# Second expert layer of an f32 transformer kernel: weights stand still in the second product, and the answers are turned back

## Chip, cores and metric

The kernel runs on one core of one Trainium2 chip. The metric is the device time of one execution in microseconds (us), from the first to the last instruction with what lies around them; lower is better.

## What is computed

x has shape 4 x 1024 x 256. Four layers follow one another, each with a layer norm ahead of it and a residual sum behind it: a delta-rule recurrence, an expert layer with ReLU, an attention layer with 16 heads, and a second expert layer with GELU and biases. The change touches only the last:

```python
logits = tokens @ gate_w + gate_b            # 4096 tokens, 8 experts
probs = softmax(logits); expert_idx = argmax(probs)
mask1 = one_hot(expert_idx, 8)
pos = sum(cumsum(mask1, axis=0) * mask1, axis=-1) - 1.0
keep = (pos < 160)                           # 160 places for each expert
dispatch = einsum('nec,nd->ecd', sec_mask, tokens)
h = gelu(einsum('ecd,edf->ecf', dispatch, w1) + b1[:, None, :])
expert_out = einsum('ecf,efd->ecd', h, w2) + b2[:, None, :]
out = einsum('nec,ecd->nd', combine_weights, expert_out)
```

D is 256, F is 1024, and everything is float32.

## The kernel before

The program is one launch with four stages, each a block of five engine programs written out by hand; every engine does its instructions in the order of the code and waits on counting semaphores. `seq_kernel` calls `delta_layer`, `experts`, `attention_layer` and `experts` again. The attention layer routes the tokens of the second expert layer: it writes each kept token's row (256 values, mean, 1/std, gate probability, token number) to its place in a table in HBM, eight experts by 160 places, and loads the first experts' rows and weights. A `Handover` object holds what passes to the expert layer: `w1` in three buffers, two of three `w2` buffers, the bias `b1` turned, and three buffers of rows (`RB` = 3).

`experts` (from L926) then does for each expert e, with the 160 rows as `nrow` = 2 halves of `rp` = 80:

- VectorE normalises the rows (L1020) into `rowsN`. TensorE turns them (L1067), four turns, and VectorE copies them into `rowsT` (L1028), with 256 features as two times 128 partitions.
- First product (L1084): for each of eight blocks f of 128 inner features, two products (k = 0, 1) with stationary `w1` of 128x128 and the 160 rows moving. Four PSUM banks (2 to 5) take turns. ScalarE applies gelu with the bias `b1` (L1007) into `hid`, inner features on the partitions.
- Second product (L1100, L1103): for each half j of the rows, one product of a row of ones with `b2`, then eight products with stationary `hid` of 128x80 and the weights `w2` of 256 columns moving, into bank 6 or 7. The answer has rows on the partitions.
- VectorE multiplies the answer with the gate probability and adds the residual (L1056), and GpSimd sends it to the tokens' places in `out` by an indirect DMA (L985).
- ScalarE's queue loads the weights of expert e + 2 when the second product of e - 1 is done (L997, L998, 1 MB each). SP's queue loads the rows of expert e + 3 when the sends of expert e have landed (L976).

TensorE's order for an expert is: first product, turns of the next expert's rows, second product. Of VectorE's waits two matter: it normalises the rows of e + 1 behind the answers of e - 1, and it copies the turned rows of e + 1 when the first product of e is done. `hid` has one buffer, so ScalarE's first gelu of an expert waits for the second product of the expert before:

```python
act.wait_ge(a_ps, e * nrow)
```

Of the kernel before, what the change touches and what calls it, by code (L numbers as in the profile page):

```python
# [6 lines left out]
F32 = mybir.dt.float32  # L7
F32R = mybir.dt.float32r
BF16 = mybir.dt.bfloat16
I32 = mybir.dt.int32  # L10
U32 = mybir.dt.uint32
ALU = mybir.AluOpType
ACT = mybir.ActivationFunctionType
AX = mybir.AxisListType

P = 128
B, S, D = 4, 1024, 256
H, DH = 16, 64
HP = H // 2
KD = D // P  # L20
# [13 lines left out]
C_ID = 0  # L34
# [39 lines left out]
def clear(nc, held):  # L74


    nc.clear_and_free_semaphores(held)
    nc.all_engine_barrier()
# [26 lines left out]
E_N = 8  # L105
F = 1024
NT = B * S // P
RB = 3
# [997 lines left out]
    clear(nc, held)  # L1106


TB = S // P


def attention_layer(nc, consts, x, WqT, WkT, WvT, bq, bk, bv, WoT, bo, out, Wr, br, W1, b1, W2, cap, slots, hand):
# [6 lines left out]
    NP = B * HP  # L1119
    NG = NP * TB  # L1120
    CH = S // 4
    TURN, STATS, NORM = 5, 3, 4
    M_STATS, M_NORM, M_TURN, M_ROUTE = 1, 2, 3, 5
    NX, M_COLS = 4, 512 - 2 * TB * E_N
    FAR = float(2 * E_N * cap)
    GROUPS = [(b, 0, TB) for b in range(B - 1)] + [(B - 1, 0, TB // 2), (B - 1, TB // 2, TB // 2)]
    held = []
    with ExitStack() as ctx:
        def sb(n, shape, dt=F32):
            return ctx.enter_context(nc.sbuf_tensor(f"at_{n}", shape, dt))  # L1130
# [15 lines left out]
        b_o = sb("b_o", [P, D])  # L1146
        x_ln = sb("x_ln", [P, TB, D])
        row = sb("row", [P, 2, TB, ROW])
        xn = sb("xn", [P, TB, D])
        bn = sb("bn", [P, TB, 6])  # L1150
# [642 lines left out]
def seq_kernel(nc, consts, x, Wq, Wk, Wv, Wbeta, b_beta, Wout, Wr, W1, W2,  # L1793
               WqT, bq, WkT, bk, WvT, bv, WoT, bo, gate_w, gate_b, w1, b1, w2, b2, out):
    def scratch(name, shape):
        return nc.dram_tensor(name, shape, F32, kind="Internal").ap()

    x2 = scratch("x2", [B, S, D])
    cap0, cap1 = int(1.25 * B * S / E_N), 160
    slots0, slots1 = scratch("slots0", [E_N * cap0, ROW]), scratch("slots1", [E_N * cap1, ROW])  # L1800
    with ExitStack() as ctx:
        hand = Handover(nc, ctx, "m0", cap0, slots0, C_PAIR, 2, 3 * HP * 2 * 2 * C)
        delta_layer(nc, consts, x, Wq, Wk, Wv, Wbeta, b_beta, Wout, (slots0, slots1), Wr, W1, W2, cap0, slots0, x2, hand)
        experts(nc, "m0", W1, None, W2, None, cap0, x2, hand)
        clear(nc, hand.held)
    with ExitStack() as ctx:
        hand = Handover(nc, ctx, "m1", cap1, slots1, C_ALL, 2, 2 * S)
        attention_layer(nc, consts, x2, WqT, WkT, WvT, bq, bk, bv, WoT, bo, out, gate_w, gate_b, w1, b1, w2,
                        cap1, slots1, hand)
        experts(nc, "m1", w1, b1, w2, b2, cap1, out, hand)  # L1810
        clear(nc, hand.held)


# [29 lines left out]
```

## Time and profile before

| | us |
|---|---|
| three runs | 3070.02, 3065.01, 3066.88 |
| median | 3066.88 |
| profiled execution | 3065.18 |
| its span, first to last instruction | 3063.4 |
| second expert layer, from its first rows to the end of the span | about 117 |

The profile is of one execution on the one core. A row of the timeline has the start, the duration, the engine, the line, the operation, output and inputs and the count; matmuls are pipelined, and the ends of TensorE's rows are modelled, so its steps are best measured from start to start. PE is TensorE's matmuls, PEld its weight loads, DVE is VectorE, ACT is ScalarE, POOL is GpSimd, SPq, ACTq and POOLq are the engines' DMA queues. In names the layer's prefix and buffer numbers are left out: `m_bank` is a PSUM bank, `m_w` a weight buffer, `m_b` a bias, `m_cst` the constants.

### The profile page before, as it was taken

To read this page: it belongs to the slowest core of one execution; us is meant where nothing else is said; L and a number is where in the kernel's file an instruction comes from. 1 tells how busy PE (TensorE), PEld (TensorE's weight loads), DVE (VectorE), ACT (ScalarE), POOL (GpSimd) and SP (SyncE) were. 2 spreads that over 40 slices of the span, in tenths; PEclk is the share of its full clock that TensorE was granted. 3 is DMA by queue.
4 is the path that set the end of the run, shared out by engine and by line. 5 is a ranking of instruction groups with operands and counts; after the bars stand their busy time and mean duration, and the time that the engine had idled before them with its cause. 6 is when DMAs were issued, how large, how long until landed. Compare 5 with 4: busy or idle time off the path is not lost. (4 is left out here: it accounts for less than half of the span.)

```text
span 3063.4 us, 75789 instructions
## 1 busy us (share of the span) xinstructions
PE 2868.0 (94%) x32180; PEld 1824.6 (60%) x32180; DVE 1668.3 (54%) x3906; ACT 1162.8 (38%) x2019; POOL 467.9 (15%) x331
## 2 busy tenths in 40 slices
PE   5999999999999769996999999999999999999979
PEld 3777777777777547775444455444545445454556
DVE  3666666676767412222666546666466654656531
ACT  2333333333333100012555535555355553555321
POOL 1232333334343221111000000000000100001011
PEclk9999999999999979998999999999999999999979
DMA  6232323223232322204000001000010000000133
GB/s 184 43 63 47 60 48 57 53 49 70 57 68 45 103 98 93 93 15 117 1 1 1 1 1 42 1 8 6 1 42 1 6 1 20 9 1 1 69 97 103
DMA packets 354929, 135.78 MB, mean 44 GB/s; under 512 B 284491, under 2 KB 342710, under 8 KB 354594
## 3 DMA queue, kind: packets, MB, share of 16 engines
q1 hardware_dynamic: 335714, 98.85, 14.4%
q10 hardware_dynamic: 13120, 20.97, 2.1%
q0 software_dynamic: 5760, 11.12, 1.1%
q8 instruction: 256, 4.19, 0.6%
q14 instruction: 79, 0.64, 0.1%
HBM read 79.58 MB, written 55.28 MB: 44 GB/s over the span
## 5 line engine op out<-in xcount | busy, mean ns | idle before, releaser
L1340 ACT ACTIVATE at_E<-at_ring,at_ntop 128x1024 f32<-128x1024 f32 x512 | 570.4, 1114 | 723.2 <-DVE at_ntop L1439 723.0
L1439 DVE TENSOR_REDUCE at_ntop<-at_ring 128x1 f32<-128x1024 f32 x512 | 603.2, 1220 | 246.4 <-PE at_ring L1720 246.4
L1720 PE MATMUL at_ring<-m_rows,at_K 64*128 64x512 f32 x2048 | 510.2, 616 | 3.0 <-ACT at_E L1340 2.6
L1757 PE MATMUL at_mix<-at_E,at_Vs 128*64 128x512 f32 x2048 | 495.9, 605 | 0.0
L1720 PEld LDWEIGHTS at_ring<-m_rows,at_K 64*128 64x128 f32 x2048 | 176.6, 186 | 330.9 <-issue 167.3
L1676 PEld LDWEIGHTS at_ring<-m_w,m_w 128*128 128x128 f32 x1016 | 174.4, 191 | 203.9 <-issue 189.7
L1676 PE MATMUL at_ring<-m_w,m_w 128*128 128x256 f32 x1016 | 288.6, 408 | 0.6 <-ACT m_w L1322 0.6
L1757 PEld LDWEIGHTS at_mix<-at_E,at_Vs 128*64 128x64 f32 x2048 | 124.2, 136 | 181.2 <-issue 156.8
L603 DVE TENSOR_TENSOR dl_part<-dl_TB,dl_blk 128x1 f32<-128x1 f32 (+14 forms) x480 | 146.0, 304 | 150.6 <-DMA dl_blk<-dl_g_blocks 140.6
L1103 PE MATMUL m_bank<-m_w,m_hid 128*128 128x256 f32 (+1 forms) x896 | 198.4, 380 | 0.7 <-DVE m_hid L1043 0.7
L1446 DVE RECIPROCAL at_rsum<-at_esum 128x2 f32<-128x2 f32 x256 | 42.2, 165 | 272.5 <-ACT at_E L1340 268.1
L1103 PEld LDWEIGHTS m_bank<-m_w,m_hid 128*128 128x128 f32 (+1 forms) x896 | 158.1, 178 | 38.0 <-issue 7.1
L1084 PE MATMUL m_bank<-m_rowsT,m_w 128*128 128x320 f32 (+1 forms) x768 | 179.7, 395 | 0.9 <-DVE m_rowsT L1028 0.9
L484 ACT ACTIVATE dl_Y<-dl_low 128x1024 f32<-128x1024 f32 x32 | 32.8, 1024 | 355.6 <-PE dl_low L782 355.6
L1084 PEld LDWEIGHTS m_bank<-m_rowsT,m_w 128*128 128x128 f32 x768 | 136.3, 195 | 42.6 <-DVE m_rowsT L1028 1.6
L392 POOL TENSOR_TENSOR dl_B<-dl_G,m_cst 128x1024 f32<-128x1024 f32 x64 | 149.4, 2354 | 42.3 <-DVE dl_G L587 42.3
L1683 PEld LDWEIGHTS at_ring<-m_w,m_w 128*128 128x128 f32 x1016 | 148.8, 191 | 10.4
L1683 PE MATMUL at_ring<-m_w,m_w 128*128 128x128 f32 x1016 | 153.6, 275 | 0.0
L1298 POOL DMA_INDIRECT slots<-at_row,at_slot_in x32 | 31.4, 981 | 713.6 <-DVE at_slot_in L1544 509.8
L1010 ACT ACTIVATE m_hid<-m_bank 128x320 f32<-128x320 f32 x64 | 28.0, 437 | 289.0 <-PE m_bank L1084 289.0
L1305 POOL TENSOR_TENSOR at_row<-at_row,at_b_o 128x2048 f32<-128x2048 f32 x4 | 18.1, 4534 | 765.5 <-DMA at_row<-x 765.5
L782 PE MATMUL dl_low<-m_w,dl_xc 128*128 128x512 f32 x256 | 124.7, 632 | 4.6 <-DVE dl_PT L592 4.6
(212 smaller groups left out, 3921.8 us busy)
## 6 DMA issues: line engine op xcount, KB each, us to landing
dl_g_blocks<-dl_G SPq DMA_DIRECT2D x64, 256.0 KB, 4.2
m_w<-L_ffn_W ACTq DMA_DIRECT2D x10, 1024.0 KB, 6.4
m_w<-L_ffn_w ACTq DMA_DIRECT2D x10, 1024.0 KB, 6.4
dl_t_blocks<-dl_TB SPq DMA_DIRECT2D x32, 256.0 KB, 2.2
slots<-dl_empty SPq DMA_DIRECT2D x25, 260.0 KB, 9.1
m_w<-L_ffn_W SPq DMA_DIRECT2D x6, 1024.0 KB, 10.5
m_w<-L_ffn_w SPq DMA_DIRECT2D x6, 1024.0 KB, 9.2
m_rows<-slots SPq DMA_DIRECT2D x8, 650.0 KB, 4.2
```

The costliest lines, as they stand in the source:

```text
L392: pool.tensor_tensor(heads(dst[:, b % 2]), heads(G[:]), by_head(cst[:, C_LVL + l * C:C_LVL + (l + 1) * C]), ALU.mult).then_inc(done, 1)
L603: dve.tensor_tensor(part[:, 0:t, 0:t], TB2[:, 0, 0:t, 0:t].rearrange("p s c -> p c s"), blk[:, 0:t, t].unsqueeze(1).broadcast_to([P, t, t] ...
L782: last = pe.matmul(c_ps[:, i], xc[:, b % NXC, k], wk[:, k, i * 512:(i + 1) * 512], start=(k == 0), stop=(k == KD - 1))
L1084: product = pe.matmul(bank[2 + n % 4][:, 0:half], w1[u][:, k, f * P:(f + 1) * P], rowsT[:, k, q * half:(q + 1) * half], start=(k == 0), st ...
L1103: product = pe.matmul(bank[6 + j % 2][0:rp, 0:D], hid[:, f, j * rp:(j + 1) * rp], w2[u][:, f], start=(f == 0 and not biased), stop=(f == F ...
L1340: act.activation(E[:, i], ring[(2 * g + h) % 3][:].rearrange("p i s -> p (i s)"), ACT.Exp, bias=ntop[:, i:i + 1], accum_out=esum[:, i:i + ...
L1439: dve.tensor_reduce(ntop[:, i:i + 1], ring[(2 * g + h) % 3][:].rearrange("p i s -> p (i s)"), AX.X, ALU.max, negate=True).then_inc(ntop_ok, 1)
L1446: dve.reciprocal(rsum[:, i:i + 2], esum[:, i:i + 2]).then_inc(rsum_ok, 1)
L1676: last = pe.matmul(ps, w[:, k, a * P:(a + 1) * P], xT[b % 2][:, k, cols], start=(k == 0), stop=(k == KD - 1))
L1683: last = pe.matmul(ps, xT[b % 2][:, k, t * P:(t + 1) * P], wv[:, k, a * P:(a + 1) * P], start=(k == 0), stop=(k == KD - 1))
L1720: last = pe.matmul(ring[(2 * g + h) % 3][:, q], K[HEAD[h], n % 2, t * P:(t + 1) * P], Q[HEAD[h], n % 2, q * 512:(q + 1) * 512], start=True ...
L1757: last = pe.matmul(mix[HEAD[h], q], Vs[:, i], E[:, i, q * 512:(q + 1) * 512], start=(t == 0), stop=(t == TB - 1))
```

## The change

The second expert layer calls a new function, `narrow_experts`, in place of `experts`. The first expert layer still calls `experts`. What differs:

- Second product: stationary `w2` of 128x128, moving `hid` of 160 columns, for two blocks k of 128 output features and eight blocks f. The answer comes turned, features on the partitions, in banks 6 and 7.
- The product with ones that added `b2` is gone. `b2` is loaded turned (`b2T`, 128 x 8 x 2, by a strided DMA at the head of SP's queue), and VectorE adds it as it moves the answer to `ansT`.
- `turn_answers`: TensorE turns the answers of expert e - 1 back with four turns into bank 5, behind the fourth of the eight blocks of expert e's first product; those of the last expert behind its second product. VectorE's last step and the sends follow the turns; a half is no longer sent before both halves are through.
- The first product has three banks (2 to 4) in place of four. `hid` has two buffers.
- VectorE waits for `b2T` once, ahead of expert 1's rows. It normalises both halves of e + 1 behind the answers of e - 1, as before.
- The weights of e + 2 are loaded as before when the second product of e - 1 is done.

```diff
+            sp.dma_start(b2T[:], b2.rearrange("e (k p) -> p e k", p=P), allow_slow_non_contiguous=True).then_inc(b2_in, 16)
...
+                if 1 <= e < E_N - 2:
+                    u = (e + 2) % 3
+                    act.wait_ge(t_ps, e * KD)
...
+                    act.wait_ge(h_ps, at + 1)
+                    if e >= 2:
+                        act.wait_ge(t_ps, (e - 1) * KD)
+                    act.activation(hid[:, e % 2, f], bank[2 + at % NH][:, 0:cap], ACT.Gelu_apprx_tanh,
+                                   bias=hand.b1[:, e, f:f + 1]).then_inc(h_ok, 1)
...
+            normalise_rows(0)
+            turned(0)
+            dve.wait_ge(b2_in, 16)
+            for e in range(E_N):
+                if e + 1 < E_N:
+                    normalise_rows(e + 1)
+                    turned(e + 1)
+                for k in range(KD):
+                    dve.wait_ge(t_ps, e * KD + k + 1)
+                    if e >= 2:
+                        dve.wait_ge(a_ps, e - 1)
+                    dve.tensor_scalar(ansT[:, e % 2, k], bank[6 + k][:, 0:cap], b2T[:, e, k:k + 1], None,
+                                      ALU.add).then_inc(t_ok, 1)
+                dve.wait_ge(a_ps, e + 1)
+                if e >= 2:
+                    dve.wait_ge(placed[(e - 2) % RB], 16 * nrow * ((e - 2) // RB + 1))
+                for j in range(nrow):
+                    here = hand.rows_of(e)[:, j]
+                    dve.scalar_tensor_tensor(ans[:, e % 2, j], bank[5][0:rp, j * D:(j + 1) * D],
+                                             here[:, D + 2:D + 3], here[:, 0:D], ALU.mult, ALU.add).then_inc(a_ok, 1)
...
+            def turn_answers(e):
+                pe.wait_ge(t_ok, (e + 1) * KD)
+                if e:
+                    pe.wait_ge(a_ok, e * nrow)
+                for j in range(nrow):
+                    for k in range(KD):
+                        last = pe.transpose(bank[5][0:rp, j * D + k * P:j * D + (k + 1) * P],
+                                            ansT[:, e % 2, k, j * rp:(j + 1) * rp], ident)
+                last.then_inc(a_ps, 1)
...
+                for f in range(FT):
+                    at = e * FT + f
+                    if at >= NH:
+                        pe.wait_ge(h_ok, at - NH + 1)
+                    for k in range(KD):
+                        product = pe.matmul(bank[2 + at % NH][:, 0:cap], w1[u][:, k, f * P:(f + 1) * P],
+                                            rowsT[:, k], start=(k == 0), stop=(k == KD - 1))
+                    product.then_inc(h_ps, 1)
+                    if f == 3 and e:
+                        turn_answers(e - 1)
+                if e + 1 < E_N:
+                    turn_rows(e + 1)
+                pe.wait_ge(h_ok, (e + 1) * FT)
+                for k in range(KD):
+                    if e:
+                        pe.wait_ge(t_ok, (e - 1) * KD + k + 1)
+                    for f in range(FT):
+                        product = pe.matmul(bank[6 + k][:, 0:cap], w2[u][:, f, k * P:(k + 1) * P], hid[:, e % 2, f],
+                                            start=(f == 0), stop=(f == FT - 1))
+                    product.then_inc(t_ps, 1)
+            turn_answers(E_N - 1)
...
-        experts(nc, "m1", w1, b1, w2, b2, cap1, out, hand)
+        narrow_experts(nc, "m1", w1, b1, w2, b2, cap1, out, hand)
```

The order of the instructions shows the two places. TensorE before, one expert in the middle of the layer and the start of the next (output shape at the end of a row):

```order
L1084 MATMUL m_bank<-m_rowsT,m_w 128x160 x16
L1067 MATMUL m_bank<-m_cst,m_rowsN 128x80 x4
L1100 MATMUL m_bank<-m_b,m_cst 80x256
L1103 MATMUL m_bank<-m_w_1,m_hid 80x256 x8
L1100 MATMUL m_bank<-m_b,m_cst 80x256
L1103 MATMUL m_bank<-m_w_1,m_hid 80x256 x8
```

TensorE in the changed kernel, the same expert, from the second product of the one before:

```order
L1268 MATMUL m_bank<-m_hid,m_w_0 128x160 x16
L1256 MATMUL m_bank<-m_rowsT,m_w 128x160 x8
L1242 MATMUL m_bank<-m_cst,m_ansT 80x128 x4
L1256 MATMUL m_bank<-m_rowsT,m_w 128x160 x8
L1232 MATMUL m_bank<-m_cst,m_rowsN 128x80 x4
L1268 MATMUL m_bank<-m_hid,m_w_1 128x160 x16
```

The 18 products of 256 moving columns have become 16 of 160, and four turns of the expert before stand in the middle of the first product.

VectorE before, from the start of the layer to the first answers:

```order
L1012 UNCONDITIONAL_BRANCH
L1020 TENSOR_SCALAR m_rowsN<-m_rows 80x256 x2
L1028 COPY m_rowsT<-m_bank 128x2x80 x2
L1020 TENSOR_SCALAR m_rowsN<-m_rows 80x256 x2
L1028 COPY m_rowsT<-m_bank 128x2x80 x2
L1056 SCALAR_TENSOR_TENSOR m_ans<-m_bank,m_rows 80x256 x2
```

VectorE in the changed kernel, the same place:

```order
L1184 UNCONDITIONAL_BRANCH
L1192 TENSOR_SCALAR m_rowsN<-m_rows 80x256 x2
L1200 COPY m_rowsT<-m_bank 128x2x80 x2
L1192 TENSOR_SCALAR m_rowsN<-m_rows 80x256 x2
L1200 COPY m_rowsT<-m_bank 128x2x80 x2
L1214 TENSOR_SCALAR m_ansT<-m_bank,m_b2T 128x160 x2
L1221 SCALAR_TENSOR_TENSOR m_ans<-m_bank,m_rows 80x256 x2
```

The bias add (L1214) stands ahead of the answers; the order of the rest is kept.

## Rows read from the trace of the kernel before

**Rows 1.** Page: busy time of each engine.

```profile
PE 2868.0 (94%) x32180; PEld 1824.6 (60%) x32180; DVE 1668.3 (54%) x3906; ACT 1162.8 (38%) x2019; POOL 467.9 (15%) x331
```

**Rows 2.** Busy time by stretch: first product of expert 0, one whole expert.

```profile
core 0: us, PE busy (x) PEld busy (x) DVE busy (x) ACT busy (x) POOL busy (x), PEclk, DMA share, GB/s
...
2948.70:2956.30 7.60, 7.37 (x36) 7.22 (x36) 0.91 (x4) 3.15 (x8) 0.00 (x0) 0.66 0.38 129
...
2964.60:2977.90 13.30, 13.05 (x73) 9.87 (x72) 2.16 (x6) 2.98 (x8) 1.82 (x2) 1.00 0.56 183
```

**Rows 3.** Chain of waits, last expert and tail: start us, us, what.

```profile
3044.63 4.35 PE m_bank L1084 x32
3048.98 0.53 issue
...
3057.98 0.49 DVE m_ans L1056
3058.52 0.52 issue
3059.05 1.13 POOLq L939
```

**Rows 4.** Timeline of TensorE, expert 1 and the start of expert 2.

```profile
2964.62 4.51 PE L1084 MATMUL m_bank<-m_rowsT,m_w 128*128 128x160 f32 x32
...
2968.97 0.44 PE L1067 MATMUL m_bank<-m_cst,m_rowsN 80*128 80x80 f32 x4
...
2969.66 0.62 PE L1100 MATMUL m_bank<-m_b,m_cst 1*80 1x256 f32 x2 [0.25 <-issue]
...
2977.93 4.51 PE L1084 MATMUL m_bank<-m_rowsT,m_w 128*128 128x160 f32 x32
```

**Rows 5.** Groups by line, one expert: weight loads of the first product.

```profile
L1084 PEld LDWEIGHTS m_bank<-m_rowsT,m_w 128*128 128x128 f32 x32 | 4.5, 190 | 0.1
```

**Rows 6.** Timeline of TensorE in the attention layer: products with 128 moving columns.

```profile
2791.63 0.61 PE L1683 MATMUL at_ring<-m_w,m_w 128*128 128x128 f32 x4
2792.07 0.33 PE L1669 MATMUL at_ring<-at_hot,m_cst 128*128 128x64 f32 x2
```

**Rows 7.** Timeline, expert 1: VectorE, ScalarE, GpSimd and the queues.

```profile
2964.82 0.48 DVE L1056 SCALAR_TENSOR_TENSOR m_ans<-m_bank,m_rows 80x256 f32<-80x256 f32 x1 [3.72 <-PE m_bank L1103]
2965.22 0.72 DVE L1020 TENSOR_SCALAR m_rowsN<-m_rows 80x256 f32<-80x256 f32 x2
2965.23 0.49 ACTq L998 DMA_DIRECT2D m_w<-L_ffn_w  x1
2965.83 1.56 ACT L1007 ACTIVATE m_hid<-m_bank,m_b 128x160 f32<-128x160 f32 x4 [9.55 <-PE m_bank L1084]
2966.14 0.91 POOL L985 DMA_INDIRECT out<-m_ans,m_rows  x1 [3.21 <-DVE m_ans L1056]
...
2972.36 13.27 SPq L976 DMA_DIRECT2D m_rows<-slots  x2
```

**Rows 8.** Timeline at the start of the layer: row turns of experts 0 and 1.

```profile
2947.48 0.85 PE L1067 MATMUL m_bank<-m_cst,m_rowsN 80*128 80x80 f32 x4 [12.39 <-DVE m_rowsN L1020]
...
2955.68 0.44 PE L1067 MATMUL m_bank<-m_cst,m_rowsN 80*128 80x80 f32 x4
```

**Rows 9.** Line L1249, a bias of 1024 values turned by its load.

```profile
DMA to landing us min/median/max: 5.9/5.9/5.9
```

**Rows 10.** Line L1259, b1 of 8192 values turned by its load.

```profile
DMA to landing us min/median/max: 10.9/10.9/10.9
```

**Rows 11.** Line L976, loads of rows in both expert layers.

```profile
DMA to landing us min/median/max: 2.3/3.4/4.3
```

**Rows 12.** DMA issues of experts 1 to 5: KB each, median us to landing.

```profile
m_w<-L_ffn_w ACTq DMA_DIRECT2D x10, 1024.0 KB, 6.4
m_rows<-slots SPq DMA_DIRECT2D x5, 162.5 KB, 2.3
out<-m_ans,m_rows POOLq DMA_INDIRECT x10, 4.1
```

**Rows 13.** Line L998, second weight load of each expert.

```profile
DMA to landing us min/median/max: 7.6/7.8/8.0
```

More of the change, by code:

```diff
@@ L1106, in experts, with narrow_experts, sb, sem @@
     clear(nc, held)
+def narrow_experts(nc, name, W1, b1, W2, b2, cap, out, hand):
+    nrow, rp = hand.nrow, hand.rp
+    FT = F // P
+    NH = 3
+    held = []
+    with ExitStack() as ctx:
+        def sb(n, shape, dt=F32):
+            return ctx.enter_context(nc.sbuf_tensor(f"{name}_{n}", shape, dt))
+        def sem(n):
+            held.append(nc.alloc_semaphore(name=f"{name}_{n}"))
+            return held[-1]
+        bank = [ctx.enter_context(nc.psum_tensor(f"{name}_bank{i}", [P, 512], F32)) for i in range(8)]
+        ready = len(hand.w2)
+        w1 = [hand.w1[:, u] for u in range(3)]
+        w2 = [w[:].rearrange("p (f d) -> p f d", d=D) for w in hand.w2]
+        w2 += [sb(f"w2_{u}", [P, FT, D])[:] for u in range(ready, 3)]
+        rowsN = sb("rowsN", [rp, nrow, D])
+        rowsT = sb("rowsT", [P, KD, cap])
+        hid = sb("hid", [P, 2, FT, cap])
+        ansT = sb("ansT", [P, 2, KD, cap])
+        ans = sb("ans", [rp, 2, nrow, D])
+        b2T = sb("b2T", [P, E_N, KD])
+        b2_in = sem("b2_in")
+        placed = [sem(f"placed{u}") for u in range(RB)]
+        rN_ok, rT_ps, rT_ok, h_ps, h_ok, t_ps, t_ok, a_ps, a_ok = map(
+            sem, ("rN_ok", "rT_ps", "rT_ok", "h_ps", "h_ok", "t_ps", "t_ok", "a_ps", "a_ok"))
+        ident = hand.cst[:, C_ID:C_ID + P]
+        out_rows = out.rearrange("b s d -> (b s) d")
+        block = ctx.enter_context(nc.Block())
+        @block.sync
+        def _(sp):
+            sp.dma_start(b2T[:], b2.rearrange("e (k p) -> p e k", p=P), allow_slow_non_contiguous=True).then_inc(b2_in, 16)
+            for u in range(ready, 3):
+                sp.dma_start(w2[u], W2[u].rearrange("(f p) d -> p f d", p=P)).then_inc(hand.w_in[u], 16)
+            for e in range(RB, E_N):
+                sp.wait_ge(placed[e % RB], 16 * nrow * (e // RB))
+                sp.dma_start(hand.rows_of(e), hand.slots_t[e]).then_inc(hand.rows_in[e % RB], 16)
+            for u in range(RB):
+                sp.wait_ge(placed[u], 16 * nrow * len(range(u, E_N, RB)))
+        @block.gpsimd
+        def _(pool):
+            for e in range(E_N):
+                for j in range(nrow):
+                    pool.wait_ge(a_ok, e * nrow + j + 1)
+                    pool.indirect_dma_start(
+                        out=out_rows, out_offset=bass.IndirectOffsetOnAxis(
+                            ap=hand.rows_of(e)[:, j, D + 3:D + 4].bitcast(I32), axis=0),
+                        in_=ans[:, e % 2, j], in_offset=None, bounds_check=B * S - 1,
+                        oob_is_err=False).then_inc(placed[e % RB], 16)
+        @block.scalar
+        def _(act):
+            for e in range(E_N):
+                if 1 <= e < E_N - 2:
+                    u = (e + 2) % 3
+                    act.wait_ge(t_ps, e * KD)
+                    act.dma_start(w1[u], W1[e + 2].rearrange("(k p) f -> p k f", p=P)).then_inc(hand.w_in[u], 16)
+                    act.dma_start(w2[u], W2[e + 2].rearrange("(f p) d -> p f d", p=P)).then_inc(hand.w_in[u], 16)
+                for f in range(FT):
[5 more added lines that the diff above has]
+                                   bias=hand.b1[:, e, f:f + 1]).then_inc(h_ok, 1)
+        @block.vector
+        def _(dve):
+            def normalise_rows(e):
+                dve.wait_ge(hand.rows_in[e % RB], 16 * (e // RB + 1))
+                if e:
+                    dve.wait_ge(rT_ps, e * nrow)
+                for j in range(nrow):
+                    here = hand.rows_of(e)[:, j]
+                    dve.tensor_scalar(rowsN[:, j], here[:, 0:D], here[:, D:D + 1], here[:, D + 1:D + 2],
+                                      ALU.subtract, ALU.mult).then_inc(rN_ok, 1)
+            def turned(e):
+                for j in range(nrow):
+                    dve.wait_ge(rT_ps, e * nrow + j + 1)
+                    if e:
+                        dve.wait_ge(h_ps, e * FT)
+                    dve.tensor_copy(rowsT[:, :, j * rp:(j + 1) * rp],
+                                    bank[j % 2][:, 0:KD * rp].rearrange("p (k t) -> p k t", k=KD)).then_inc(rT_ok, 1)
+            normalise_rows(0)
+            turned(0)
+            dve.wait_ge(b2_in, 16)
+            for e in range(E_N):
+                if e + 1 < E_N:
[10 more added lines that the diff above has]
+                    dve.wait_ge(placed[(e - 2) % RB], 16 * nrow * ((e - 2) // RB + 1))
+                for j in range(nrow):
+                    here = hand.rows_of(e)[:, j]
+                    dve.scalar_tensor_tensor(ans[:, e % 2, j], bank[5][0:rp, j * D:(j + 1) * D],
+                                             here[:, D + 2:D + 3], here[:, 0:D], ALU.mult, ALU.add).then_inc(a_ok, 1)
+        @block.tensor
+        def _(pe):
+            def turn_rows(e):
+                for j in range(nrow):
+                    pe.wait_ge(rN_ok, e * nrow + j + 1)
+                    if e:
+                        pe.wait_ge(rT_ok, e * nrow)
+                    for k in range(KD):
+                        last = pe.transpose(bank[j % 2][:, k * rp:(k + 1) * rp],
+                                            rowsN[:, j, k * P:(k + 1) * P], ident[0:rp, 0:rp])
+                    last.then_inc(rT_ps, 1)
+            def turn_answers(e):
+                pe.wait_ge(t_ok, (e + 1) * KD)
+                if e:
+                    pe.wait_ge(a_ok, e * nrow)
+                for j in range(nrow):
+                    for k in range(KD):
+                        last = pe.transpose(bank[5][0:rp, j * D + k * P:j * D + (k + 1) * P],
+                                            ansT[:, e % 2, k, j * rp:(j + 1) * rp], ident)
+                last.then_inc(a_ps, 1)
+            turn_rows(0)
+            for e in range(E_N):
+                u = e % 3
+                pe.wait_ge(rT_ok, (e + 1) * nrow)
+                pe.wait_ge(hand.w_in[u], 32 * (e // 3 + 1))
+                for f in range(FT):
+                    at = e * FT + f
+                    if at >= NH:
[9 more added lines that the diff above has]
+                pe.wait_ge(h_ok, (e + 1) * FT)
+                for k in range(KD):
+                    if e:
+                        pe.wait_ge(t_ok, (e - 1) * KD + k + 1)
+                    for f in range(FT):
+                        product = pe.matmul(bank[6 + k][:, 0:cap], w2[u][:, f, k * P:(k + 1) * P], hid[:, e % 2, f],
+                                            start=(f == 0), stop=(f == FT - 1))
+                    product.then_inc(t_ps, 1)
+            turn_answers(E_N - 1)
+    clear(nc, held)
```

## Prediction, made before the changed kernel was run

> **What bounds the kernel now.** I read the page's line of busy time, then the time by expert, then the steps of one expert on TensorE, then VectorE, ScalarE and the queues beside them. TensorE is busy for 94% of the span [rows 1]. The changed layer is the last stage. The table by stretches [rows 2] has one expert as 13.3 us, in which TensorE is busy 13.05 us at a granted clock of 1.00 (2.4 GHz), VectorE 2.16, ScalarE 2.98 and GpSimd 1.82. The last part of the chain of waits [rows 3] is TensorE alone, with a hole of 0.53 us, and behind it one answer on VectorE and a send. So in this layer TensorE's stream of products sets the time, except in its first microseconds and in its tail.
>
> The timeline of one expert [rows 4] gives the steps by the starts of their first instructions. The first product (L1084) takes 2964.62 to 2968.97, 4.35 us. The row turns (L1067) and the wait for the last gelu fill the 0.69 us to 2969.66. The second product with its bias (L1100, L1103), both halves of the rows, runs until the next expert's first product at 2977.93, 8.27 us. The sum is 13.31. (An f32 product is two instructions in the trace, a turn is one.) The first product has 32 instructions of stationary 128x128 and 160 moving columns: 4.35 / 32 = 0.136 us each. The second product moves 256 columns in each of its 32, and 80 of the array's 128 output rows are used.
>
> **The change, part by part.** All of it lies on TensorE's path, since nothing else is near full.
>
> 1. The second product. It becomes 16 products, 32 instructions, each with stationary w2 of 128x128 and 160 moving columns, the bias products gone. That is the shape of the first product, so I price it from that row: 4.35 us for 8.27. Gain 3.92 an expert, 8 experts: **-31.4**.
>
> 2. Its first weight load. In the old order the wait for the last gelu was followed by a one-row bias weight; now a full 128x128 load follows it. The load's own duration is 0.19 [rows 5], of which the array may hide part: between 0 and 0.19, I take 0.1, eight times: **+0.8** (0 to 1.5).
>
> 3. The turns of the answers. Seven experts have them between products 4 and 5 of the next expert's first product: 4 turns with 128 moving columns. The nearest row is four 128-column instructions at full clock, 2791.63 to 2792.07, 0.44 us [rows 6]; the row turns with 80 columns, 0.28 to 0.44 [rows 4], are the low end. 7 x 0.43 = **+3.0** (2.0 to 4.3, if each also costs a load of 0.19).
>
> 4. Three banks for the first product instead of four. ScalarE issues two weight loads at an expert's start, so its first gelu begins at 2965.83, 1.2 us after the products [rows 4, 7]. The fourth product starts 3 x 0.544 = 1.63 us after the first, at 2966.25, and now wants that gelu's bank, which is free at 2965.83 + 0.39 and a signal, 2966.3; then its weight load is late. I take 0.2 for experts 1 to 5, which have those loads: **+1.0** (0 to 1.5). Later products wait on a gelu that ended 0.4 us before.
>
> 5. VectorE's order. The rows of expert e+1 are normalised behind the answers of expert e-1. These used to come at the start of the first product; now they come after the turns, in its middle. From the old rows, an answer starts 0.2 us after TensorE goes on, the normalising 0.40 after one answer [rows 4, 7]; with two answers now in a row the first normalised half is ready at 0.2 + 0.4 + 0.4 + 0.4 = 1.4 us, and the row turns stand 4 products = 2.18 us behind the answer turns. Slack 0.7: cost **0**, bounded above by 0.3 an expert (2.0) should each of the four steps have another 0.25 of wait in it. What hides it is the second half of the first product; without it the 1.4 us would be bare. The bias add, 2 x 0.4, runs in the first half.
>
> 6. The tail. Before, one answer, one send [rows 3]. Now: the second half's bias add with its signals 0.55, turns from a standing start 0.65, two answers, of which the second is hidden behind the first send, and a second send on GpSimd behind the first, 0.9 + 0.3: **+2.4** (2.0 to 3.0).
>
> 7. The start. b2 comes turned, 2048 single elements of 4 bytes, ahead of the third w2 on SP's queue, and VectorE waits for it before it normalises expert 1's rows. Queued behind that wait are those rows, their copies and so TensorE's turns at 2955.68 [rows 8]. SP issues at 2947; the nearest rows are a load of 1024 single elements, landed in 5.9 us [rows 9], and one of 8192 that shared its time with others, 10.9 us [rows 10]. At 6.6 us (by number of elements between the two) it lands at 2953.6, 0.4 us of normalising follow, and the turns find them: **0**; at 10.9 us it is +2.9. The w2 load behind it has until expert 2, some 20 us.
>
> The sum is -31.4 + 0.8 + 3.0 + 1.0 + 2.4 = **-24.2**, on the profiled execution's 3065.2: 3041.0. That execution lies 1.7 below the median of 3066.9, within the three runs' 3065.0 to 3070.0; against the median it would be 3042.7. I say 3042.0. An expert's pitch would be 5.04 + 0.43 + 0.2 + 0.1 + 4.35 = 10.1 us.
>
> The single elements of step 7: the Trainium skill, DMA: Bandwidth & Descriptors, section Rules for kernel authors, says that a strided last dimension costs one descriptor for each element and should be rearranged. [...]
>
> **The rivals.**
>
> *The ring of row buffers ends the pitch.* Expert e+3's rows may load only when the sends of expert e have landed. Before, from the last answer's start (2964.82) to the issue of that load (2972.36) went 7.54 us, of which the send's flight was 6.2, as it shared the queues with 2 MB of weights; the load then takes 2.3 to 4.3 [rows 7, 11, 12]. Total 9.8 to 11.8, with 13.7 to spend. Now GpSimd has two sends one behind the other (+0.9), but they start 3 us later against the weights, whose 2 MB are down 7.8 us after the second issue at 2965.23 [rows 7, 13], so the flight should shorten by up to 2: 8.8 to 10.7. The allowance is 10.1 + 0.4 + 0.7 of slack = 11.2. For: the margin is thin. Against: the typical load of 2.3. At the worst, 11.8 + 0.9 = 12.7, expert 3 is 1.5 late, and about half of that each later one: +4.5, 3046.
>
> *b2 lands late.* As in step 7, +3.0, and TensorE idle for that long in a stretch whose clock is already low (0.66 [rows 2]): 3045 to 3047.
>
> *Slower: the weight loads are not hidden.* Place: all 32 instructions of a second product. If each load's 0.19 [rows 5] stood ahead of its 0.136, the product would take 32 x 0.326 = 10.4 us for 8.27, +17.3 in all, with the other terms 3089. It decides from 0.23 us an instruction. Against it stands the first product, same shapes, at 0.136 with its loads within. The Trainium skill, TensorE: Matmul & The Clock Gate, Part 3, The mechanism, says that a weight load overlaps running matmuls only when their row groups differ; here all are full height. By that rule it would be this 3089; the trace of the first product disagrees with it.
>
> *The clock falls.* In the layer's first product it was 0.66, after 12 us in which TensorE stood still [rows 2, 8]; holes of 0.25 to 0.53 us later did not lower it [rows 2, 3]. At 1.2 GHz an expert's 9.4 us of products would cost 9.4 more: two such experts leave 3060, a gain of 0.2% or none, four are +13, 3079. Only holes far longer than I forecast would do it.
>
> *It does not do what it says.* The order of instructions, written by hand, shows the 16 products and the 4 turns an expert; I give this nothing.
>
> **How the numbers follow.** My sum 0.75; the ring 0.10; b2 late 0.09; unhidden loads 0.01; the clock 0.03, of which 0.02 ends within 0.2% and 0.01 slower; some 0.02 for a gain larger than my low ends. A measurement of this kernel can tell 0.2%, 6 us, from no change. Faster is 0.96, same 0.02, slower 0.02. The range: all costs at their low ends give -31.4 + 0 + 2.0 + 0 + 2.0 = -27.4, which is 3037.8 to 3039.5 by base; at their high ends -31.4 + 1.5 + 4.3 + 1.5 + 2.0 + 3.0 = -19.1, 3046.1 to 3047.8; a rival on the likely sum 3045 to 3047. With 1 us below for the runs' own spread: 3037 to 3049.
>
> **What would show it.** Right: second products of about 4.4 us in 32 instructions; TensorE's pitch near 10.1; no idle time of TensorE ahead of the row turns; fourth products of experts 1 to 5 about 0.2 late; b2's landing within 7 us; the row loads landed before VectorE asks; about 7.8 us from the last product to the end. Wrong: a second product above 5 us, waits of VectorE on a DMA in each of experts 3 to 7, or a granted clock under 1.00 after expert 1. The prediction is wrong if the pitch is under 9.7 or over 10.9.

## The result, and the profile after

The changed kernel takes 3040.9 us in the median of five runs (3035.1 to 3042.8), the kernel before 3070.0 in five beside it (3065.0 to 3078.6). The ratio is 0.9909, 95% interval 0.9896 to 0.9921: 28 us less, at least 24 and at most 32. The profiled execution took 3040.3 us, 24.9 less than that of before.

The prediction was 3042 us, 24.2 us less on the profiled execution. The trace puts the two layers beside each other. From the first second product of the layer to the end of the span were 107.1 us before (2956.33 to 3063.4) and are 83.7 now (2954.76 to 3038.5): 23.3 less. The layer's first row turns stand 1.5 us earlier (2947.48 and 2946.02) behind stages that the change does not touch. Over the executions of this study that start lay between 2944 and 2961 us, so the medians carry the other stages' spread too; below, times of the layer are compared in the trace.

Busy time by stretch of the changed kernel: its first product of expert 0, then from second product to second product, then the tail.

```profile
core 0: us, PE busy (x) PEld busy (x) DVE busy (x) ACT busy (x) POOL busy (x), PEclk, DMA share, GB/s
2947.29:2954.76 7.47, 7.26 (x37) 7.11 (x37) 1.04 (x4) 3.15 (x8) 0.00 (x0) 0.67 0.52 141
2954.76:2965.13 10.37, 9.95 (x72) 9.53 (x73) 2.83 (x10) 2.93 (x8) 0.95 (x1) 1.00 0.44 155
2965.13:2975.14 10.01, 9.80 (x73) 9.53 (x73) 2.84 (x10) 2.99 (x8) 1.95 (x3) 1.00 0.68 228
...
2995.14:3006.33 11.19, 10.10 (x72) 9.56 (x73) 2.99 (x9) 2.96 (x8) 2.71 (x3) 1.00 0.73 230
3006.33:3016.16 9.83, 9.62 (x75) 9.45 (x74) 3.00 (x10) 3.14 (x8) 1.03 (x2) 1.00 0.30 90
...
3030.69:3038.50 7.81, 0.64 (x4) 0.38 (x4) 1.26 (x3) 0.00 (x0) 1.84 (x2) 0.72 0.08 22
```

The pitch of 13.3 us [rows 2] is now 10.0, with three exceptions to be read here: 10.37 in the first stretch, 11.19 in one later, and 9.83 to 9.88 in the last two, which load no weights. The two stretches left out between the rows of 10.01 and 11.19 are 10.00 each.

The timeline of one expert, the counterpart of [rows 4] and [rows 7]:

```profile
2965.13 4.61 PE L1268 MATMUL m_bank<-m_hid,m_w 128*128 128x160 f32 x32 [0.20 <-ACT m_hid L1181]
...
2969.58 2.46 PE L1256 MATMUL m_bank<-m_rowsT,m_w 128*128 128x160 f32 x16
...
2970.78 1.02 ACT L1181 ACTIVATE m_hid<-m_bank,m_b 128x160 f32<-128x160 f32 x3 [5.71 <-PE m_bank L1256]
...
2971.88 0.60 PE L1242 MATMUL m_bank<-m_cst,m_ansT 128*80 128x128 f32 x4
...
2972.32 2.34 PE L1256 MATMUL m_bank<-m_rowsT,m_w 128*128 128x160 f32 x16
2972.52 0.87 DVE L1221 SCALAR_TENSOR_TENSOR m_ans<-m_bank,m_rows 80x256 f32<-80x256 f32 x2 [2.35 <-PE m_bank L1242]
...
2973.31 0.72 DVE L1192 TENSOR_SCALAR m_rowsN<-m_rows 80x256 f32<-80x256 f32 x2
...
2974.49 0.44 PE L1232 MATMUL m_bank<-m_cst,m_rowsN 80*128 80x80 f32 x4
...
2975.14 4.61 PE L1268 MATMUL m_bank<-m_hid,m_w 128*128 128x160 f32 x32 [0.20 <-ACT m_hid L1181]
```

Read from start to start: second product 4.45 us (before 8.27), first half of the first product 2.30, answer turns 0.44, second half 2.17, row turns and the wait for the last gelu 0.65. The sum is 10.01.

The stretch of 11.19 us is explained by the chain of waits and by the one row of VectorE that waits for a load.

```profile
2993.81 1.01 POOL out L1162
2994.82 0.30 issue
2995.13 4.76 DMA out<-m_ans,m_rows
2999.91 5.29 DMA m_rows<-slots
3005.26 0.29 issue
3005.56 0.54 DVE m_rowsN L1192
```

```profile
2999.79 0.40 ACTq L1174 DMA_DIRECT2D m_w<-L_ffn_w  x1
3000.23 0.49 ACTq L1175 DMA_DIRECT2D m_w<-L_ffn_w  x1
```

The chain has left TensorE here: it goes through a send of expert 3, then the load of expert 6's rows into the same buffer. That load took 5.29 us; the median of the five is 2.4, much as before [rows 12]. It was issued at 2999.91, and ScalarE's queue (second fence, timeline) had issued the first of 2 MB of weights at 2999.79. TensorE lost 1.2 us. The loads of expert 4 and expert 6 run closer to the weights than those between: in this execution the loads of experts 3 to 6 were issued 1.93, 0.43 and 1.68 us ahead of the next weights and then 0.12 us behind them. Why every second one is tight was not looked into.

### The profile page after: what moved, and what is told of

Its sections match the earlier page's. It is cut to its first block, busy times and chain, and to the rows that moved or that the text cites. A ratio compares the mean times of both kernels' runs of the same rounds, so it can differ in the third digit from the quotient of the medians.

```text
span 3038.5 us, 75802 instructions
## 1 busy us (share of the span) xinstructions
PE 2841.8 (94%) x32180; PEld 1821.0 (60%) x32180; DVE 1671.4 (55%) x3922; ACT 1162.5 (38%) x2019; POOL 468.6 (15%) x331
## 4 chain that ended last, share of the span: by engine, by line
PE 51%; DVE 1%; DMA 1%; issue 0%; ACT 0%; POOL 0%; POOLq 0%; ACTq 0%; DVEq 0%
PE at_ring L1886 16%; PE at_mix L1923 16%; PE at_ring L1842 9%; PE at_ring L1849 4%; PE at_ring L1855 4%; PE m_bank L1268 1%; PE m_bank L1256 1%; PE at_ring L1828 0%; PE at_ring L1821 0%; PE at_ring L1815 0%; DMA m_rows<-slots 0%; DMA at_x_ln<-x 0%; DMA out<-m_ans,m_rows 0%; DVE at_ntop L1605 0%; PE m_bank L1242 0%
## 5 line engine op out<-in xcount | busy, mean ns | idle before, releaser
L484 ACT ACTIVATE dl_Y<-dl_low 128x1024 f32<-128x1024 f32 x32 | 32.8, 1024 | 354.3 <-PE dl_low L782 354.3
L1084 PE MATMUL m_bank<-m_rowsT,m_w 128*128 128x320 f32 x512 | 141.0, 437 | 0.5 <-DVE m_rowsT L1028 0.5
L1103 PE MATMUL m_bank<-m_w,m_hid 128*128 128x256 f32 x640 | 139.6, 379 | 0.7 <-DVE m_hid L1043 0.7
L1103 PEld LDWEIGHTS m_bank<-m_w,m_hid 128*128 128x128 f32 x640 | 121.0, 190 | 17.3 <-issue 1.2
L607 DVE TENSOR_REDUCE dl_TB<-dl_part 128x1 f32<-128x1 f32 (+14 forms) x480 | 114.9, 239 | 16.5
## 6 DMA issues: line engine op xcount, KB each, us to landing
m_w<-L_ffn_W SPq DMA_DIRECT2D x6, 1024.0 KB, 11.2
```

Source lines behind the costliest of these rows:

```text
L1084: product = pe.matmul(bank[2 + n % 4][:, 0:half], w1[u][:, k, f * P:(f + 1) * P], rowsT[:, k, q * half:(q + 1) * half], start=(k == 0), st ...
L1103: product = pe.matmul(bank[6 + j % 2][0:rp, 0:D], hid[:, f, j * rp:(j + 1) * rp], w2[u][:, f], start=(f == 0 and not biased), stop=(f == F ...
```

## The experiments

The edits are to the changed kernel but in e1. "Layer" is the time from the first second product to the end of the span: 107.1 us before, 83.7 changed. Where no ratio is given, the experiment has a single execution, and its trace is what is read.

**e1: which part of the gain is the bias.**

```diff
-                        pe.matmul(bank[6 + j % 2][0:rp, 0:D], hand.cst[0:1, C_ONE:C_ONE + rp], b2_sb[:, e],
-                                  start=True, stop=False)
```

> The kernel before, its 16 bias products (one-row weight, 256 columns, 32 instructions) left out, so b2 is not added in the second expert layer. My theory: the 31.4 us gained on the second products are 8.8 us of bias products (from start to start 0.56 us for each of 16, 2969.66 to 2970.22) and 22.6 us of columns, 256 against 160 in each of 32 instructions. So an expert's pitch falls from 13.31 to about 12.2 us and the kernel gets 8.8 us faster than before. Rival: the bias products are the larger part, because a one-row weight load breaks the stream (holes of 0.37 us in the weight loads stand ahead of each); then more than 12 us are gained, and the pitch comes under 11.8.

Ratio to before 0.9968 (0.9954 to 0.9982), 9.8 us; layer 96.4 us, 10.7 less. TensorE's timeline, one expert:

```profile
2971.39 7.11 PE L1101 MATMUL m_bank<-m_w,m_hid 128*80 128x256 f32 x32 [0.25 <-issue]
2978.34 4.51 PE L1084 MATMUL m_bank<-m_rowsT,m_w 128*128 128x160 f32 x32
```

The 32 instructions take 6.95 us, 0.217 each, where with the two bias products they took 8.27 [rows 4]. Half of the difference is 0.66 us for each bias product, more than the 0.56 that its start-to-start row shows: beside the bias products the 32 others take 7.13 us, 0.18 more than here. The pitch is 11.98 us, between my 12.2 and the rival's 11.8, so the bias was worth more than I expected. So of 3.82 us saved in an expert's second product 1.32 are the bias and 2.50 the columns (6.95 to 4.45).

**e2: the same product in 64 instructions of 80 columns.**

```diff
+                    for q in range(nrow):
...
-                        product = pe.matmul(bank[6 + k][:, 0:cap], w2[u][:, f, k * P:(k + 1) * P], hid[:, e % 2, f],
+                            product = pe.matmul(bank[6 + k][:, q * rp:(q + 1) * rp], w2[u][:, f, k * P:(k + 1) * P],
+                                                hid[:, e % 2, f, q * rp:(q + 1) * rp],
```

> The changed kernel, its second product done for each half of the rows apart: 64 instructions of 80 moving columns with a 128x128 weight load each, in place of 32 of 160. Same arithmetic. My theory: a load of 128x128 has a rate of its own of 0.11 us (from the trace of before: four products with 8 columns at full clock take 0.44 us, 2319.84 to 2320.28), the columns 0.067 us, and the longer of the two sets the pace: 64 x 0.11 = 7.0 us for 4.45, an expert's pitch about 12.6 us, the kernel 20 us slower than the changed one, some 4 us faster than before. Rival 1, columns alone count: 64 x 0.067 = 4.3 us, no difference. Rival 2, loads and columns add up: 64 x 0.177 = 11.3 us, 55 us slower than the changed kernel.

Ratio to before 0.9998 (0.9987 to 1.0008); layer 104.3 us, 20.5 more than the changed kernel's.

```profile
2965.62 7.37 PE L1269 MATMUL m_bank<-m_hid,m_w 128*128 128x80 f32 x64 [0.20 <-ACT m_hid L1181]
2972.83 2.46 PE L1256 MATMUL m_bank<-m_rowsT,m_w 128*128 128x160 f32 x16
```

The kernel before has four products with the same weight load and only 8 columns:

```profile
2319.84 0.51 PE L1662 MATMUL at_ring<-at_wr,at_m_xT 128*128 128x8 f32 x4
2320.28 1.94 PE L1757 MATMUL at_mix<-at_E,at_Vs 128*64 128x512 f32 x8
```

From start to start these four take 0.44 us, 0.11 each. e2 takes 7.21 us for 64, 0.113 each: the pace of the 128x128 weight loads, not that of 80 columns (0.068, half of 0.136), nor the sum of the two. It falls on my theory and against both rivals. The gain over before is nearly gone with twice the loads; the runs' medians cannot show what is left of it (2.8 us in the layer).

**e3: four banks.** The first product takes `bank[1 + at % 4]`, both halves of the row turns bank 0.

> The changed kernel with four banks for the first product; the row turns of both halves share one bank, and VectorE copies behind both. My theory: the first half of the first product of experts 1 to 5, which takes 2.30 us in the changed kernel (2.66 in expert 1), takes 2.18 as in experts 6 and 7, as the fourth product no longer waits for the late first gelu: 1.0 us in all. The copy of the rows ends 0.1 us later and costs nothing. Rival: the 2.30 us come from something else (the turns, the weight loads' issue), and stay.

```profile
2970.07 2.34 PE L1256 MATMUL m_bank<-m_rowsT,m_w 128*128 128x160 f32 x16
2972.24 0.60 PE L1242 MATMUL m_bank<-m_cst,m_ansT 128*80 128x128 f32 x4
```

2.17 us in every expert, where the changed kernel has 2.66 once and 2.30 four times: 0.49 + 4 x 0.13 = 1.0 us, as expected. The layer is 81.6 us; the other 1.2 us are the late load, which this execution did not have.

**e4: the turns three blocks later.**

```diff
-                    if f == 3 and e:
+                    if f == 6 and e:
```

> The changed kernel with the answers' turns behind the seventh of the eight blocks of the first product in place of the fourth. My theory of step 5: from the turns' start to the first normalised half are 1.83 us (2971.88 to 2973.71) and a signal; behind the seventh block only the turns' 0.44 and one block's 0.54 us lie between, so TensorE waits about 0.9 us ahead of the row turns of six experts, 5 to 6 us in all. Rival: the row turns depend on something else in the stream and the place of the answers' turns is free: 0. If the ring of row buffers counts as well, single experts show VectorE waiting for rows.

Ratio 0.9949 (0.9931 to 0.9967), layer 87.1 us.

```profile
2976.65 0.60 PE L1242 MATMUL m_bank<-m_cst,m_ansT 128*80 128x128 f32 x4
2977.09 0.71 PE L1256 MATMUL m_bank<-m_rowsT,m_w 128*128 128x160 f32 x4
2978.54 0.68 PE L1232 MATMUL m_bank<-m_cst,m_rowsN 80*128 80x80 f32 x4 [0.74 <-DVE m_rowsN L1192]
```

The row turns start 1.45 us after the start of the last block, which lasts 0.54: 0.91 us late, in six experts. The pitch is only 0.7 us longer (10.71), as the wait for the last gelu behind the row turns is over by then. The layer is 3.4 us longer than the changed kernel's, or 4.6 with the late load counted, which this execution did not have: the waits are as expected, but their cost in all is less than the 5 to 6 us. That the second half of the first product hides VectorE's 1.4 us is shown.

**e5: the changed kernel again.**

> The changed kernel, once more. In its profiled execution VectorE waited once, 1.8 us, for the rows of expert 6, which TensorE felt as 1.2 us; in three variants of it nobody waited there. Theory: it hangs on tenths of a microsecond. There the send landed and the load of rows was issued at 2999.91, 0.12 us behind the issue of 2 MB of weights (2999.79), and took 5.3 us; the other loads, issued ahead of the weights, took 2.3 to 2.4. So in this execution either every load of rows is issued ahead of the weights and nobody waits, or one is not, and it takes over 4 us. Rival: expert 6 has a fixed cause (its place in the ring), and its wait of 1 to 2 us stands there again whatever the order of issues. The time is again about 0.991 of before.

Ratio 0.9908 (0.9878 to 0.9939), layer 83.9 us. The late load stands at another expert, at 4 in place of 6. Timeline:

```profile
2988.17 0.39 ACTq L1174 DMA_DIRECT2D m_w<-L_ffn_w  x1
2988.28 0.33 SPq L1153 DMA_DIRECT2D m_rows<-slots  x1
2988.59 0.49 ACTq L1175 DMA_DIRECT2D m_w<-L_ffn_w  x1
2993.68 0.77 DVE L1192 TENSOR_SCALAR m_rowsN<-m_rows 80x256 f32<-80x256 f32 x2 [1.89 <-DMA m_rows<-slots]
```

Issued 0.11 us behind the weights, it landed in 5.4 us and cost TensorE 1.1 us. The other four were issued ahead of weights or beside none; the median of the five is 2.4. So it is not tied to expert 6, though in both executions it stands at one of the two experts whose loads run close to the weights. In every trace of this study a load of rows issued behind weights in this layer took 5.3 us or more (three loads), and none issued ahead of them more than 3.2 us. No run moved this order by itself; e6 was meant to.

**e6: the sends 2 us later.** GpSimd fills an unused buffer (`pool.memset`, 2048 columns) and waits for it before each expert's first send.

> The changed kernel; GpSimd fills an unused buffer of 2048 columns ahead of each expert's first send, about 2 us that depend on nothing else. Theory (the ring): the loads of rows are then issued at 2981.4 in place of 2979.4 of a pattern whose weights are issued at 2979.8, so they all fall behind the weights, take 5 us or more for 2.4 and land some 2 us after TensorE wants them. TensorE waits ahead of the row turns of experts 4 to 7 (the weights stop after expert 5), 1 to 3 us each, 4 to 9 us in all. Rival: the sends are off the path with several microseconds of room; then only the tail is 2 us longer.

The theory fell in its first step. The loads of rows were issued 0.4 to 1.0 us ahead of the weights, as before, and landed in 2.3 to 2.5 us. The sends, 2 us later, flew 2.3 us in the median in place of 3.3: started near the end of the weights' transfer they lose no time to it, so they landed little later than before. TensorE did wait, 0.41 us ahead of six experts' row turns, 2.5 us in all where 4 to 9 were expected, and the layer is 86.4 us, 2.7 more than the changed kernel's, with a tail that is 1.8 longer. But the waits had another reason:

```profile
2981.50 0.87 DVE L1226 SCALAR_TENSOR_TENSOR m_ans<-m_bank,m_rows 80x256 f32<-80x256 f32 x2 [2.35 <-PE m_bank L1247]
2982.05 1.80 POOL L1165 MEMSET m_idle<- 128x2048 f32 x1 [5.53 <-DVE m_ans L1226]
...
2982.30 2.01 DVE L1197 TENSOR_SCALAR m_rowsN<-m_rows 80x256 f32<-80x256 f32 x2
```

VectorE's normalising took 2.01 us for 0.72 beside GpSimd's fill, 1.70 of them in its first half. So e6 does not test the ring; it is no measure of late sends.

**e7: four buffers of rows.**

```diff
-RB = 3
+RB = 4
```

> The changed kernel with four buffers of rows in place of three, in both expert layers; one more expert's rows are loaded ahead. Theory (the ring): a load of rows has a whole expert, 10 us, more room, so no wait of VectorE for rows however the issues fall, and no pitch above 10.1 us but expert 1's 10.4. Against an execution without a late load it gains nothing. Rival: the late load of expert 6 was the weights' traffic alone and VectorE waits for rows here too.

No wait for rows, pitch 10.00 us (10.63 in expert 1), layer 82.9 us. But all of its four loads were issued ahead of the weights and landed in 2.3 to 2.5 us, so it does not show that the room is needed. e10 does.

**e8: the weights later.** The two loads of ScalarE's queue stand behind the gelu of block f = 3.

> The changed kernel; ScalarE issues the two weight loads behind its fourth gelu in place of ahead of its first. Theory of step 4: the third bank only hurts because the first gelu is late; with the loads moved, the first half of the first product takes 2.18 us in experts 1 to 5 too (2.30 and 2.66 before), 1.0 us in all. Beside it the fifth gelu is 0.9 us late, which may give part of it back in the second half (0.1 to 0.2 us an expert). For the ring: the weights start 2 us later, so the loads of rows are ahead of the next weights; the sends, which share the queues with the weights now from the start, fly longer. I expect no wait of VectorE for rows. Rival: the fourth product waits for the bank anyway (three are too few), and the 2.30 stay.

```profile
2970.09 2.34 PE L1256 MATMUL m_bank<-m_rowsT,m_w 128*128 128x160 f32 x16
2972.27 0.60 PE L1242 MATMUL m_bank<-m_cst,m_ansT 128*80 128x128 f32 x4
...
3018.79 0.85 PE L1232 MATMUL m_bank<-m_cst,m_rowsN 80*128 80x80 f32 x4 [3.75 <-DVE m_rowsN L1192]
3019.43 7.03 PE L1268 MATMUL m_bank<-m_hid,m_w 128*128 128x160 f32 x32
3026.30 2.34 PE L1256 MATMUL m_bank<-m_rowsT,m_w 128*128 128x160 f32 x16
```

The first half takes 2.18 us with three banks: the third bank costs only where ScalarE's first gelu is late. On the ring I was wrong, and dearly: the layer is 88.4 us, 4.6 longer. The sends now fly 5.6 us in the median, up to 7.1, and one load of rows was issued 0.22 us behind weights:

```profile
3012.47 0.37 ACTq L1181 DMA_DIRECT2D m_w<-L_ffn_w  x1
3012.69 0.30 SPq L1153 DMA_DIRECT2D m_rows<-slots  x1
```

It took 5.6 us. (A second one, ahead of its weights, was merely late through its send and cost 0.5 us.) TensorE stood still for 3.75 us, and the second product behind it took 6.87 us. Busy time by stretch:

```profile
3010.09:3018.79 8.70, 4.95 (x39) 4.69 (x37) 1.73 (x5) 3.15 (x8) 1.82 (x2) 0.93 0.62 208
3018.79:3026.30 7.51, 7.51 (x37) 7.47 (x38) 1.29 (x4) 0.00 (x0) 0.00 (x0) 0.62 0.35 114
```

The granted clock fell to 0.62 in the mean of the second row: most of it ran at 1.2 GHz. One late load cost 3.75 us of standing and 2.4 of slow products.

**e9: both edits, e3 and e7.**

> The changed kernel with both edits: four banks for the first product and four buffers of rows. Theory: both small losses go, whatever the order of issues: pitch 9.88 us for experts 1 to 6, no wait of VectorE for rows, from the first second product to the end of the span 81.8 us or a little less (in the changed kernel 83.7 and 83.9 us in its two profiled executions, of which 1.0 is the bank and 1.1 to 1.2 the late load). Against before about 0.990, which the spread of the runs can hardly tell from the changed kernel's 0.991. Rival: the waits come back in another place (the turned rows' single bank, the extra load at the layer's start), and the layer takes as long.

Ratio to before 0.9917 (0.9904 to 0.9931), 3038.5 us in the median of five runs beside 3065.6 of before. The layer is 81.6 us, every pitch 9.88 or 9.89, no wait for rows. By the trace it is 2.2 us better than the changed kernel; by the runs the two are not told apart.

**e10: e7 and e8 together.**

> Weights issued behind the fourth gelu, as in e8, and four buffers of rows. In e8 TensorE lost 0.5 us at expert 4, and at expert 6 3.75 us and then 2.4 us more in a second product of 6.87 us at the low clock. Theory (the ring alone is the cause): with one more expert of room no load of rows is late, the clock stays at 1.00, pitch 9.88 us throughout with three banks, and the time from the first second product to the end is 81.8 us, 7 us less than e8's 88.4. Rival: late weights themselves are the harm (a w1 or w2 that comes late, or its traffic), then waits remain.

```profile
3010.12 4.61 PE L1268 MATMUL m_bank<-m_hid,m_w 128*128 128x160 f32 x32 [0.21 <-ACT m_hid L1176]
3014.57 2.34 PE L1256 MATMUL m_bank<-m_rowsT,m_w 128*128 128x160 f32 x16
3020.01 4.61 PE L1268 MATMUL m_bank<-m_hid,m_w 128*128 128x160 f32 x32 [0.20 <-ACT m_hid L1176]
```

Pitch 9.88 to 9.89 throughout, layer 81.6 us, 6.8 less than e8. The sends flew as long as in e8 (median 5.4, up to 6.7). Two loads of rows were issued at 2987.20 and 3006.74, and VectorE's normalising of those pitches stood at 2988.52 and 3008.30: with three buffers both would have been too late for it even at the shortest load of 2.2 us; with four their rows were due a pitch later. The late weights and the long flights are still there, and nothing is lost, so e8's loss came through the ring of three; each of the two kernels was executed once.

**e11: b2 behind w2.** The two lines of SP's queue are exchanged.

> The changed kernel with the load of b2 behind the third w2 (1 MB) on SP's queue in place of ahead of it. Step 7: VectorE needs b2 by 2953.3 of a pattern in which the layer's loads are issued at 2945.5, 7.8 us later; alone at the head b2 landed in 2.8 to 3.4 us. Behind w2, which takes 5.8 to 6.4 us, it lands 6.5 to 9.5 us after the first issue, so TensorE waits between 0 and 2 us ahead of expert 1's row turns and loses nothing elsewhere. Rival: the small elements slip in between the packets of w2 and b2 lands in 3 to 4 us again, nobody waits.

b2 landed 6.1 us after its own issue, 6.5 after that of w2, VectorE waited 4.8 us for it, and TensorE's turns, 2953.87, found the rows ready: the lower end of the expectation, cost 0. The layer is 82.3 us, with no late load of rows in this execution. There was 1.4 us of room left (normalising ended at 2952.4).

## Why the prediction was right, and where its steps were not

The sum and the range held, and so did most terms. By its steps:

1. *Second product*, 4.35 expected, and step 2, *its first load*, 0.1: together 4.45, measured 4.45. The estimate by shape was exact. The load overlapped as in the first product, so the rival of unhidden loads is refuted, and with it, for this kernel, the rule on row groups in the Trainium skill (TensorE: Matmul & The Clock Gate, Part 3, The mechanism): all loads here are full height and e2's pace of 0.113 us is that of the longer of the two, not their sum. The same section also lets a load run ahead when it goes to the background weight buffer, and that would fit these rows. How the gain divides was not forecast; e1 gives 10.6 us to the bias and 20 to the columns.
2. *Turns of the answers*, step 3: 0.43 expected, 0.44 measured.
3. *Three banks*, step 4: 1.0 us in all, as e3 and e8 confirm, but unevenly: 0.49 in expert 1, where ScalarE's second issue took 0.91 us in place of 0.49, and 0.13 in the others for the 0.2 that I took. In e5 expert 1 cost 0.78. The total is right partly by luck.
4. *VectorE's order*, step 5: slack 0.7 expected. The first normalised half was ready at 2973.71, TensorE's next weight load stood at 2974.36: 0.65. e4 took the cover away and got the 0.91 us that this implies.
5. *Tail*, step 6: 7.8 us expected, 7.81 measured.
6. *Start*, step 7: the cost of 0 was right, the landing was not. 6.6 us were estimated, 2.8 measured (2.8 to 3.4 over the runs that kept the order). The rows I priced from [rows 9, 10] were loads in queues with more than a megabyte ahead of them or beside them, and that can explain most of their time: in e11 the same b2 took 6.1 us behind 1 MB. The single elements, which the Trainium skill (DMA: Bandwidth & Descriptors, Rules for kernel authors) advises against, cost TensorE nothing here at 2048 of them; VectorE waited 1.1 us.
7. *The ring of row buffers* was the step that missed. The forecast held it at 0 and named it as a rival at 4.5 us; it came at 1.2 us in the first execution and 1.1 in the second, in one expert of five. Its direction was right and its mechanism incomplete. From the answers (2992.52) to the issue of the load went 7.4 us, as forecast; the load was put at 2.3 to 4.3 us and took 5.29, so the whole was 12.7 against an allowance of 11.2. The forecast sign "no idle time of TensorE ahead of the row turns" failed at that expert. What goes with the long load in every trace is that it is issued behind the next weights (5.3 to 5.6 us in e5, e8 and the changed kernel) and not ahead of them, be it by a tenth of a microsecond (at most 3.2 us, 2.3 to 2.5 in most). In the kernel before, the same load was issued at 2972.36, 5.8 us ahead of the next weights (13.3 us behind 2964.8) [rows 2, 7], so this could not be seen in its trace as a number, but it could be read there: the distance shrinks by more than the pitch does. I expected such delays to add up over the experts, by halves; the next pitches were undisturbed.

The sum without the late load is 24.2 less on paper and 23.3 + 1.2 = 24.5 in the trace. What the median gained beyond the layer's 23.3 us I put down to spread of the other stages; that was not tested.

The rival of the falling clock was right in its mechanism and wrong in its reach: 3.75 us of standing still was enough (e8), the holes of up to 1.08 us in e5 were not.

## What to carry to other kernels

Where both operands fit either way, let the operand stand still that makes instructions few and their moving side no wider than needed, but price the weight loads as a floor: here a 128x128 f32 load sets 0.11 us an instruction, so by my estimate moving fewer than about 130 columns (0.113 us at 0.136 for 160) gains nothing more. When a pitch shrinks, list every transfer whose time to its deadline is the pitch less a constant, and look at which large transfer it will be issued beside; a spare buffer removed the dependence on a tenth of a microsecond here (e10). Of a small load, ask what it stands behind before asking how small its pieces are.

## What the runs showed of the hardware

- In the second expert layer a 163 KB load took at most 2.9 us when issued 0.17 us or more ahead of 2 MB of weights on another queue (the longest in e8), 3.2 us when issued 0.10 us ahead (e10), and 5.3 to 5.6 us when issued 0.11 to 0.22 us behind them (changed kernel, e5, e8).
- Sends beside 2 MB of weights fly the longer the earlier in that transfer they start: median flights of 2.3 us (e6), 3.3 (changed) and 5.6 (e8) for sends that start late, in the middle and early in it. The last sends, which have no weights beside them, are in these medians and took 2.3 to 2.4.
- After 3.75 us without work TensorE ran the second product behind its row turns in 6.87 us for 4.45, at a granted clock of 0.62 over the stretch (e8), that is at 1.2 GHz for most of it.
- VectorE's normalising of two halves took 2.01 us in place of 0.72 beside a fill of 1.80 us on GpSimd, though the two touch different buffers. The Trainium skill, SBUF — State Buffer, Who interferes with whom, says that the two engines share a port pair that one of them holds for a whole instruction, and that VectorE's `tensor_scalar` can be of the kind that asks for it. The rows agree: the first half, started 0.25 us behind the fill, took 1.70 us and ended 0.15 us after it.
